# A vision tower with routed experts: rows picked and put back by products with 0/1 matrices in float32r parts, the putting back in products of 128 columns

**Trace summary.** The page is one execution under the profiler, slowest core; times in us unless marked ns, Lnnn a source line. Parts: engine busy times, 40 slices in busy tenths (PEclk is TensorE's granted clock), DMA queues, the critical chain, the costliest instruction groups (busy, mean ns, idle before and its releaser), DMA issues. The chain is left out here.

```text
span 1601.2 us, 31422 instructions
## 1 busy us (share of the span) xinstructions
PE 1394.1 (87%) x9532; PEld 1219.7 (76%) x9532; DVE 1032.4 (64%) x3908; ACT 754.3 (47%) x1678; POOL 661.7 (41%) x723
## 2 busy tenths in 40 slices
PE   2799989989972299999999959997999999999998
PEld 2689889988872276667777747775899999999997
DVE  0576666657657267787777757422677777777776
ACT  2477757757750034443333449611444444444443
POOL 0121221122122677887777100000555556555563
PEclk9999989989975599999999979999999999999999
DMA  4303331331013213332323233475111111111110
GB/s 172 133 18 125 134 105 49 113 133 41 21 41 108 54 38 97 94 83 63 95 77 95 82 98 115 123 240 165 30 40 44 44 42 37 39 44 44 42 37 15
DMA packets 164483, 126.89 MB, mean 79 GB/s; under 512 B 14093, under 2 KB 157372, under 8 KB 161724
## 3 DMA queue, kind: packets, MB, share of 16 engines
q1 hardware_dynamic: 156220, 113.18, 23.2%
q0 software_dynamic: 8192, 12.88, 3.1%
HBM read 93.29 MB, written 32.71 MB: 79 GB/s over the span
## 5 line engine op out<-in xcount | busy, mean ns | idle before, releaser
L859 POOL DMA_INDIRECT gathered<-scratch_xn,slot_row x256 | 252.9, 988 | 94.2 <-issue 74.5
L1731 PE MATMUL ps_f<-f_xnT_parts,l_wide 128*128 128x384 f32 x891 | 180.1, 346 | 1.6 <-DVE f_h L1957 1.6
L1719 POOL TENSOR_TENSOR f_lexp<-f_consts,f_lsub 128x24 f32<-128x24 f32 x33 | 137.8, 4175 | 90.6 <-DVE f_lsub L1907 90.6
L1731 PEld LDWEIGHTS ps_f<-f_xnT_parts,l_wide 128*128 128x128 f32 x891 | 151.3, 188 | 1.8 <-issue 1.8
L433 PE MATMUL ps_tokens<-pixelsT,patch_wT 112*128 112x224 f32 (+1 forms) x560 | 133.8, 392 | 9.9 <-ACT pixelsT L565 6.1
L386 POOL TENSOR_TENSOR ln_var_eps<-ln_meanvar,ln_eps 99x4 f32<-99x4 f32 x64 | 13.2, 207 | 295.8 <-DVE ln_meanvar L721 294.7
L1167 PE MATMUL ps_e_ring<-expert_rows,gated_onehot 98*99 98x128 f32 x1024 | 127.2, 281 | 0.3 <-issue 0.3
L433 PEld LDWEIGHTS ps_tokens<-pixelsT,patch_wT 112*128 112x128 f32 (+1 forms) x560 | 115.7, 214 | 15.1 <-ACT pixelsT L565 7.8
L1167 PEld LDWEIGHTS ps_e_ring<-expert_rows,gated_onehot 98*99 98x99 f32 x1024 | 119.4, 172 | 1.0 <-issue 0.5
L1817 ACT ACTIVATE f_gate<-ps_f 128x384 f32<-128x384 f32 x132 | 65.0, 492 | 104.1 <-PE ps_f L1731 102.9
L1741 PE MATMUL ps_f<-l_down,f_hidden 128*128 128x128 f32 x792 | 110.2, 283 | 0.0
(11 more groups left out here) (203 smaller groups left out, 3285.2 us busy)
## 6 DMA issues: line engine op xcount, KB each, us to landing
pixels<-in_x SPq DMA_DIRECT2D x24, 1200.5 KB
toeplitz<-scratch_apad SPq DMA_DIRECT2D x128, 153.1 KB
scratch_h<-front_rows SPq DMA_DIRECT2D x8, 792.0 KB
scratch_xn<-xn SPq DMA_DIRECT2D x8, 792.0 KB
h_rows<-scratch_h SPq DMA_DIRECT2D x8, 792.0 KB
front_rows<-scratch_xs SPq DMA_DIRECT2D x16, 396.0 KB
front_rows<-scratch_xs SPq DMA_DIRECT2D x66, 96.0 KB, 2.6
front_rows<-scratch_res SPq DMA_DIRECT2D x66, 96.0 KB, 2.6
```

The costliest lines, as they stand in the source:

```text
L859: nc.gpsimd.indirect_dma_start(we["got"][:, b, j, :], None, t["xn1"].rearrange("b s d -> (b s) d"), bass.IndirectOffsetOnAxis(ap=keep["slo ...
L1719: nc.gpsimd.tensor_tensor(lexp[:, :, :].rearrange("p j e -> p (j e)"), cons[:, 2, :], lsub[:, :, :].rearrange("p j e -> p (j e)"), ALU.pow ...
L1731: x = nc.tensor.matmul(psum(s)[:, 0:COL], w["wide"][:, a, c], xnp[:, b, :], start=p == 0, stop=p == 2)
```

**Timings so far.**

| What | Value |
| --- | --- |
| time, median of 3 runs | 1608.28 us (1607.55 to 1614.36) |
| time of the profiled execution | 1602.96 us |
| its span | 1601.2 us |
| mean granted clock of TensorE | 0.938 |
| TensorE products busy | 1394.1 us (87%) |
| VectorE busy | 1032.4 us (64%) |
| ScalarE busy | 754.3 us (47%) |
| GpSimd busy | 661.7 us (41%) |

**Reference program.**

```python
    def _L0_ffn_ref(x, Wg, W1, b1, W2, b2):
        import jax, jax.numpy as jnp
        import numpy as np
        B, L, H, E, F, C = (8, 2048, 128, 8, 256, 2)
        b, l, h = x.shape
        e = Wg.shape[1]
        k = min(max(int(l * C / e), 1), l)
        S = jax.nn.softmax(x @ Wg, axis=-1)
        St = jnp.swapaxes(S, 1, 2)
        G, I = jax.lax.top_k(St, k)
        ex = jnp.take_along_axis(x[:, None], I[..., None], axis=2)
        hmid = jax.nn.gelu(jnp.einsum('bekh,ehf->bekf', ex, W1) + b1[None, :, None, :], approximate=False)
        out = jnp.einsum('bekf,efh->bekh', hmid, W2) + b2[None, :, None, :]
        vals = G[..., None] * out
        new_x = jnp.zeros_like(x).at[jnp.arange(b)[:, None, None], I].add(vals)
        return new_x
...
    h = _L0_tok_ref(x, L0_tok_W, L0_tok_b, L0_tok_token, L0_tok_pos)
    h = h + _L0_attn_ref(_layernorm(h, axis=-1))
    h = h + _L0_ffn_ref(_layernorm(h, axis=-1), L0_ffn_Wg, L0_ffn_W1, L0_ffn_b1, L0_ffn_W2, L0_ffn_b2)
    h = h + _L1_attn_ref(_layernorm(h, axis=-1), L1_attn_Wu, L1_attn_bu, L1_attn_Wv, L1_attn_bv, L1_attn_Wo, L1_attn_bo, L1_attn_Wp, L1_attn_bp, L1_attn_W1, L1_attn_b1, L1_attn_W2, L1_attn_b2, L1_attn_W3, L1_attn_b3, L1_attn_Wz, L1_attn_bz)
    h = h + _L1_ffn_ref(_layernorm(h, axis=-1), L1_ffn_router, L1_ffn_shared_gate, L1_ffn_shared_up, L1_ffn_shared_down, L1_ffn_W_gate, L1_ffn_W_up, L1_ffn_W_down)
    return h
```

**Modification.** The stage `choose_tokens` goes away as a stage of its own. The images are taken in 4 parts of 16. The first part's tokens are chosen at the start of `experts`; the other parts' steps are placed between VectorE's instructions in the experts' half of every second group. The chosen indices go to memory and come back to all 99 partitions, and GpSimd (for the first group GpSimd and VectorE) compares them with the number of each row, which gives a 0/1 matrix of 99 rows by 392 columns for each half of an image's tokens. The rows are not gathered any more: they are loaded whole, split into two float32r parts (ScalarE makes the high one, GpSimd the low one), and the fetch is four float32r products of 392 columns, summed in PSUM.

The gate moves from the one-hot matrix to the rows: ScalarE scales them as it copies them out of PSUM and makes the high part, and GpSimd the low part. The scatter is then sixteen float32r products of 128 columns for an image, summed in PSUM, instead of eight float32 ones. The bias of the experts' output moves from VectorE to ScalarE. `h1` and `h2` share one double buffer, and the scaled rows overwrite the normalised ones.

```diff
--- before.py
+++ after.py
@@ sync engine of experts @@
+                def normed(g):
+                    sp.dma_start(xr[:, :, :, :], rows("xn1", g)).then_inc(xin, 16)
...
+                def chosen(p):
+                    sp.wait_ge(spr, p + 1)
+                    sp.dma_start(t["slots"][p * D:(p + 1) * D, :], idxf[:, p, :]).then_inc(ids, 16)
+
+                def want(g, h):
+                    sp.wait_ge(ids, 16 * (g // 2) + 16)
+                    src = bass.AP(t["slots"].tensor, (g * GI + h * HALF) * EK, [[0, TP], [EK, HALF], [1, EK]])
+                    sp.dma_start(wanted[:, h, :, :], src).then_inc(iin[h], 16)
...
@@ gpsimd @@
-                def gathers(g, images):
-
-                    if g < NG:
-                        for b in images:
-                            pool.wait_ge(exr, GI * (g - 1) + b + 1)
...
+                def select(g, b):
+
+                    if b % HALF == 0:
+                        pool.wait_ge(iin[b // HALF], 16 * g + 16)
+                    if g:
+                        pool.wait_ge(exr, GI * (g - 1) + b + 1)
+                    for q in range(2):
+                        x = nc.gpsimd.tensor_scalar(sel[:, b, q, :], wanted[:, b // HALF, b % HALF, :], tc[:, q:q + 1], None, ALU.is_equal)
+                    x.then_inc(pmr, 1)
+
+                def normed_low(g, k):
+                    pool.wait_ge(xhr, 4 * g + k + 1)
+                    b = slice(2 * k, 2 * k + 2)
+                    nc.gpsimd.tensor_tensor(xp[:, 1, b, :, :], xr[:, b, :, :], xp[:, 0, b, :, :].bitcast(F32), ALU.subtract).then_inc(xlr, 1)
+
+                def rows_low(g, b):
+                    pool.wait_ge(vhr, GI * g + b + 1)
+                    nc.gpsimd.tensor_tensor(vp[:, b % 2, :, 1, :], vr_[:, b % 2, :, :], vp[:, b % 2, :, 0, :].bitcast(F32), ALU.subtract).then_inc(vlr, 1)
+
...
+                for k in range(4):
+                    normed_low(0, k)
+                pool.wait_ge(tokr, 2)
+                for b in range(HALF):
+                    select(0, b)
+                pool.wait_ge(pmr, HALF)
+                pool.sem_inc(pmr, HALF)
                 for g in range(NG):
-                    gathers(g + 1, range(3, GI))
-                    roots(g, 0)
-                    gathers(g + 2, range(2))
-                    roots(g, 1)
-                    gathers(g + 2, range(2, 3))
+                    if g:
+                        roots(g - 1, 0, 4)
+                    if g + 1 < NG:
+                        for k in range(4):
+                            normed_low(g + 1, k)
+                            select(g + 1, 2 * k)
+                            select(g + 1, 2 * k + 1)
+                    for b in range(GI):
+                        rows_low(g, b)
+                        if g == NG - 1 and b in (3, 5):
+                            roots(g, (b - 3) // 2, 1)
+                roots(NG - 1, 2, 1)
+                roots(NG - 1, 3, 1)
@@ tensor @@
-                    pe.wait_ge(rwr, GI * g + b + 1 + GI)
+                    pe.wait_ge(vlr, GI * g + b + 1)
                     pe.wait_ge(hotr, GI * g + b + 1)
                     for q in range(2):
                         for j in range(NPAIR):
-                            x = nc.tensor.matmul(slot(f"spread{b}")[0:TP, q * D:(q + 1) * D], hot[:, b, j, q * TP:(q + 1) * TP], vr_[:, b % 2, j, :], start=j == 0, stop=j == NPAIR - 1)
+                            for a in range(2):
+                                x = nc.tensor.matmul(slot(f"spread{b}")[0:TP, q * D:(q + 1) * D], hot[:, b, j, q * TP:(q + 1) * TP], vp[:, b % 2, j, a, :], start=j + a == 0, stop=j + a == NPAIR)
                     x.then_inc(full, 1)
 
+                def fetch(g, b):
+
+                    take(pe, g, f"fetch{b}")
+                    pe.wait_ge(xlr, 4 * (g + 1) + b // 2 + 1)
+                    if isinstance(g, int) and g < 0 and b >= HALF:
+                        pe.wait_ge(pdr, b - HALF + 1)
+                    else:
+                        pe.wait_ge(pmr, GI * (g + 1) + b + 1)
+                    for q in range(2):
+                        for a in range(2):
+                            x = nc.tensor.matmul(slot(f"fetch{b}")[:, 0:EK], xp[:, a, b, q, :], sel[:, b, q, :], start=q + a == 0, stop=q + a == 2)
+                    x.then_inc(full, 1)
+
...
+                def body(g, more, before, behind):
+                    hidden(g, 0)
+                    for e in range(E0):
+                        if e + 1 < E0:
+                            if e == 0 and before is not None:
+                                pe.wait_ge(tab, before + 1)
+                            hidden(g, e + 1)
+                        output(g, e)
+                    if more:
+                        fetch(g, 0)
+                        fetch(g, 1)
+                    to_rows(g, 0)
+                    to_rows(g, 1)
+                    for b in range(GI):
+                        if b + 2 < GI:
+                            to_rows(g, b + 2)
+                            if more:
+                                fetch(g, b + 2)
+                        spread(g, b)
+                        if b == 3 and behind is not None:
+                            tables(behind)
+
...
-                    pe.wait_ge(gat[b], 64 * (g + 1) + 64)
-                    for j in range(NPAIR):
-                        x = nc.tensor.transpose(slot(f"fetch{b}")[:, j * SLOT2:(j + 1) * SLOT2], got[:, b, j, :], ident[0:SLOT2, 0:SLOT2])
...
@@ scalar @@
+                def normed_high(g, k):
+                    if k == 0:
+                        act.wait_ge(xin, 16 * g + 16)
+                    b = slice(2 * k, 2 * k + 2)
+                    nc.scalar.copy(xp[:, 0, b, :, :], xr[:, b, :, :]).then_inc(xhr, 1)
...
+                def biased(g, e):
+                    filled(act, g, f"out{e}")
+                    nc.scalar.activation(eo[:, :, e, :], slot(f"out{e}")[:, 0:GI * KTOP].rearrange("p (b k) -> p b k", k=KTOP), ACT.Identity, bias=bcol[:, 2, e:e + 1]).then_inc(eor, 1)
+
...
+                        if e:
+                            biased(g, e - 1)
+                        if more and e < 4:
+                            normed_high(g + 1, e)
+                        if later and e >= 4:
+                            rescale(g - 1, e - 4)
+                    biased(g, E0 - 1)
                     for b in range(GI):
                         filled(act, g, f"rows{b}")
-                        nc.scalar.copy(vr_[:, b % 2, :, :].rearrange("p j d -> p (j d)"), slot(f"rows{b}")[0:SLOT2, :]).then_inc(rwr, 1)
-                    rescale(g, 0)
-
-                body(0)
+                        if not (isinstance(g, int) and g == 0 and b < 2):
+                            act.wait_ge(vlr, GI * g + b - 1)
+                        for j in range(NPAIR):
+                            c = g * (GI * NPAIR) + b * NPAIR + j
+                            x = nc.scalar.activation(vr_[:, b % 2, j, :], slot(f"rows{b}")[0:SLOT2, j * D:(j + 1) * D], ACT.Copy, scale=slot_gate[:, bass.ds(c, 1)])
+                        x.then_inc(rwr, 1)
+                        act.wait_ge(rwr, GI * g + b + 1 + GI)
+                        if b >= 2:
+                            filled(act, g, f"spread{b - 2}")
+                        nc.scalar.copy(vp[:, b % 2, :, 0, :], vr_[:, b % 2, :, :]).then_inc(vhr, 1)
+
@@ vector @@
+                def best(p, i):
+
+                    r, w8 = i // 3, slice(8 * (i // 3), 8 * (i // 3) + 8)
+                    if i:
+                        v.wait_ge(dv, found[0])
+                    else:
+                        v.wait_ge(wkr, p + 1)
+                    if i % 3 == 0:
+                        x = nc.vector.max(val[:, w8], work[:, p, :])
+                    elif i % 3 == 1:
+                        x = nc.vector.max_index(idx[:, w8], val[:, w8], work[:, p, :])
+                    else:
+                        x = nc.vector.match_replace(work[:, p, :], val[:, w8], work[:, p, :], -1.0)
+                    found[0] = step(x)
+
+                def part_slots(p):
+
+                    v.wait_ge(dv, found[0])
+                    nc.vector.tensor_copy(idxf[:, p, :], idx[:, 0:KTOP])
+                    for j, src in enumerate((idx, val)):
+                        for h in range(2):
+                            x = nc.vector.tensor_scalar(halves[:, j, h * KTOP:(h + 1) * KTOP], src[:, 0:KTOP], odd[:, h:h + 1], None, ALU.mult)
+                    x.then_inc(spr, 1)
+
...
+                def onehot(g, b, j):
+                    c = g * (GI * NPAIR) + b * NPAIR + j
+                    x = nc.vector.tensor_scalar(hot[:, b, j, :], tok[:, :], slot_idx[:, c:c + 1], None, ALU.is_equal)
...
+                def body(g):
+                    part = g // 2 + 1 if g % 2 == 0 and g + 2 < NG else None
+                    more, last = g + 1 < NG, g == NG - 1
+                    if g % 2 == 0:
+                        v.wait_ge(tab, g // 2 + 1)
                     for e in range(E0):
```

(108 more changed lines are left out.)

208 lines of the change are left out of this document (107 added, 101 removed).

**Outcome.** Run time went up by 5.4%.

| What | Before | After |
| --- | --- | --- |
| time, median | 1611.32 us (1607.55 to 1621.61, 4 runs) | 1694.27 us (1693.77 to 1702.98, 4 runs) |
| span of the profiled execution | 1601.2 us | 1692.4 us |
| mean granted clock of TensorE | 0.938 | 0.882 |
| first expert product of the loop | 556.76 us | 525.05 us |
| end of the last scatter | 924.9 us | 1027.7 us |

The ratio is 1.0537, with a 95% interval of 1.0493 to 1.0582. The experts' loop starts 31.7 us sooner, takes 502.6 us in place of 368.1 (plus 134.5), and the way from its end to the next stage is 9.8 us shorter. That makes plus 93.0 us at the start of the values stage; the span grew by 91.2 us, so the later stages are nearly as long as before.

A forecast was written before the change was run, and what follows sets the result against it. TensorE was taken to set the pace in the row half, with GpSimd's gathers hidden behind it. 1608 - 37 + 27 + 112 = 1710, put at about 1700 us for slightly cheaper products at steady pace; range 1575 to 1725.

The forecast's parts named there:

- the largest term: Scatter on TensorE: sixteen float32r products per image take 3.50 us, adding 1.75 an image, 112 us over 64.
- At 128 columns float32r gives no gain over float32: Scatter on TensorE: assumed a 128-column float32r product costs as much as a float32 one, two records, 0.219 us.
- The prediction's alternative: Scatter: narrow float32r product takes one record, 0.109 us or less; time about 1600 or 1575 us; chance of faster 0.29.
- whether GpSimd's own work fits in the group: Experts' loop: GpSimd's comparisons and subtractions, about 33 us a group, and the roots fit in over 60 us.
- The start: minus 37 us.: Start of experts: waits for the first part's tokens alone, some 18 us after its indices; begins near 520, not 556.76.
- The fetch: plus 27 us.: Fetch on TensorE: four float32r products of 392 columns, 0.81 us against 0.33, plus 27 us over 56 fetches.

**Why the time was right and its largest term was not.**

**The main cause.** The kernel became slower (1694.27 us against 1611.32) because TensorE's granted clock is 0.50 in six of the eight row halves of the experts' loop, a row half being the part of a group of 8 images in which TensorE goes image by image. The six groups with a slow row half grew by 20.2 us each on average against the same groups before the change, the two others by 6.2 and 6.9. That difference, 13.7 us six times, is 82 of the 134.5 us by which the loop grew. With the two parts of the rows in products of 256 columns, the second half of which was left out of the addition, the clock came back to 1.00 some 3 to 7 us into a row half and the kernel took 1597.0 us. With eight float32 products of 128 columns it came back too, mostly as soon, and the kernel took 1647.5 us. In both the gap before the row half stayed as long.

**The predicted time, 1700 us.** It holds, within 6 us, but by luck: the largest term, 112 us for the scatter, has another nature than was said. At full clock the sixteen products save 0.38 us an image, 24 us over 64. The loop was to grow by 139 us (the 112, and 27 for the fetch) and grew by 134.5: 82 us are the low clock of six row halves, and 52 us are what eight groups add at the rate of the two others. In those the dearer fetch and the cheaper scatter nearly cancel; gaps and low clock at the borders, which the sum had not, make up most of it.

**"At 128 columns float32r gives no gain over float32, so the scatter costs 1.75 us an image more, 112 us in all."** This step is wrong. At full clock sixteen such products take 1.37 us, less than the 1.75 of the eight float32 products (two records each) that they replace. At 0.50 they take 2.60. The kernel before, with nothing changed but sixteen narrow float32r products in place of the eight, took 1606.4 us against 1608.6. The mistake was to price the product by itself, and to take the clock of the rows of before as given. The prediction's alternative (a single record of 0.109 us or less, and a time of 1600 or 1575 us) had the price right and the time wrong, since it too assumed the clock of before.

**The clock as a mechanism of this kernel.** The changed kernel has gaps of 2.3 to 4.7 us on TensorE near the end of most experts' halves and shorter ones behind them, and around them the clock falls. The kernel before had gaps too, of 2.93 us in five groups, and lost some 3 to 7 us of full clock behind four of them; its float32 scatter was back at 1.00 each time. The narrow float32r scatter mostly is not: with TensorE busy in 33.00 of 33 us the clock stayed at 0.50 until the float32 products of the next experts' half. The Trainium skill, page "TensorE: Matmul & The Clock Gate", section "What's actually happening", says that "the default state is throttled, and activity releases the throttle". The trace agrees for the experts' products (1.00 from 660 to 678 us), and adds that a TensorE without a gap in its records is not enough: the form of the products matters. Nor is it a strict rule. In one row half of the changed kernel, and in most of the kernel before with the narrow scatter, the clock was at 1.00 and stayed there, and with GpSimd's comparisons cut short two row halves came back to 1.00 some 17 us into a stretch without a gap, with the same narrow products. The runs show that making the products wider, or float32, ends the low stretches within some 3 to 7 us, in one group 14; why the narrow ones hold the low clock in some row halves and not in others stays open.

**Where the gap comes from.** VectorE is late: it normalises four tiles in 2.5 us while GpSimd compares 392 columns at a time (1.3 us for one such instruction), and in 1.1 us when GpSimd is quiet. ScalarE waits for it, and TensorE for ScalarE. Moving ScalarE's wait away only made gaps of 6.0 to 12.0 us directly behind VectorE (1720.9 us), the two longest in the groups in which VectorE also chooses tokens, work that the change put there. Cutting GpSimd's comparisons from 392 columns to 8 shortened the gaps to 1.4 to 2.4 us and brought 1646.9 us. The prediction looked only at whether GpSimd's own work fits in the group, and not at what it does to VectorE. The Trainium skill, page "GPSIMD Engine Reference", section "Specifications", lists the SBUF interfaces as shared with VectorE, with contention for VectorE instructions in a two-port mode or with two SBUF inputs. The durations of 2.5 and 1.1 us agree with sharing; no run here tells which of these conditions the normalising meets.

**"The start: minus 37 us."** Right in kind, 31.7 us measured: the way from the spread indices to the first expert product took 24 us, not 18. GpSimd's eight comparisons, 10.35 us for them, and the fetches at a clock of 0.50 were dearer than assumed. The end of the loop gave another 9.8 us that was not in the sum.

**"The fetch: plus 27 us."** Right in size at full clock: four products of 392 columns take 0.81 us (764.22 to 765.03), as forecast. At half clock they take 1.46.

**The rest of the loop.** The two groups without a slow row half are 6.2 and 6.9 us longer than before (52.8 against 46.6 and 47.8 against 40.9), a term that the prediction did not have. In the first of them an image takes 2.55 us against 2.52, so this is not the row products. TensorE's idle time before its instructions in the loop grew from 25.7 to 49.4 us, 3 us a group, and the first eight expert products of that group, at the low clock, take 5.6 us against 4.2. What is left was not taken apart.

**What to carry to other kernels.**

When products are exchanged for others, price them at both levels of TensorE's clock, and ask which level they will meet and whether they can bring it back: here one and the same sixteen products were 0.38 us cheaper or 0.85 us dearer than what they replaced. A gap of a few microseconds in front of narrow float32r products can cost several times its length (here gaps of 2.3 to 4.7 us, and some 14 us for a group whose row half then ran at the low clock); with the two parts side by side in one wider product the row half came back to the full clock (1597.0 us), and with float32 products too (1647.5 us). Work moved to GpSimd has to be counted a second time, as what it slows on VectorE.

**What the hardware showed that was not expected.**

- One float32r product, from start to start at full clock: 0.086 us for 128 columns, 0.119 for 256, 0.20 for 392. Halving the width saves only 0.033 us, so two parts of 128 columns cost 0.17 us, and both in one product 0.12.
- At a granted clock of 0.50 the narrow product takes 0.163 us, and with TensorE busy in 33.00 of 33 us the clock did not rise. With GpSimd's comparisons cut short it did rise in two row halves with the same products, behind some 17 us at 0.50.
- Four VectorE instructions of 99x128 took 2.54 us with GpSimd busy beside them and 1.11 us with GpSimd quiet.
